# Weights over time in a decay cross attention, a shared PSUM bank, and an output weight in three bf16 parts

**Profiler page.** One profiled execution on the slowest core, in us unless ns is written; L12 is line 12 of the kernel. 1 busy time (PEld: TensorE's weight loads), 2 busy tenths in 40 slices (PEclk: granted clock), 3 DMA queues, 4 the chain that ended last, 5 costly groups with the idle time before them and its releaser, 6 DMA issues.

```text
span 2331.9 us, 32604 instructions
## 1 busy us (share of the span) xinstructions
PE 1938.6 (83%) x11224; PEld 1429.3 (61%) x11224; DVE 1505.2 (65%) x2666; ACT 1117.3 (48%) x2556; POOL 969.4 (42%) x691
## 2 busy tenths in 40 slices
PE   6677698786699894799999999967888779977999
PEld 5111176345699772577777777756777655544888
DVE  5698824566544474566666666549999957756443
ACT  4444322342223255655555555546667536633443
POOL 2699901120100141244544445459999930012221
PEclk9688898798899997899999999979999989998999
DMA  4111001002000502000000000000000020000000
GB/s 151 40 32 32 0 1 55 19 16 108 19 0 0 217 1 93 1 1 1 1 1 1 1 1 1 1 18 1 1 1 1 26 74 1 1 1 0 6 8 8
DMA packets 20864, 54.76 MB, mean 23 GB/s; under 512 B 8319, under 2 KB 13608, under 8 KB 18424
## 3 DMA queue, kind: packets, MB, share of 16 engines
q1 hardware_dynamic: 20728, 53.01, 6.7%
HBM read 44.61 MB, written 1.05 MB: 20 GB/s over the span
## 4 chain that ended last, share of the span: by engine, by line
PE 45%; DVE 22%; issue 11%; ACT 10%; POOL 10%; SPq 1%; DMA 0%; DVEq 0%; POOLq 0%; ACTq 0%
POOL sbuf L1225 4%; DVE sbuf L2223 3%; PE psum L4136 3%; PE psum L4078 3%; DVE sbuf L2909 3%; PE psum L3459 2%; POOL sbuf L1233 2%; ACT sbuf L1812 2%; DVE psum L3044 2%; PE psum L4126 2%; PE psum L4562 1%; PE psum L4583 1%; PE psum L4569 1%; POOL sbuf L1091 1%; DVE sbuf L2901 1%
## 5 line engine op out<-in xcount | busy, mean ns | idle before, releaser
L1225 POOL TENSOR_TENSOR sbuf<-sbuf 128x1035 f32<-128x1035 f32 x128 | 248.3, 1969 | 0.9 <-ACT sbuf L1880 0.9
L4209 PE MATMUL psum<-sbuf 128*128 128x128 f32 (+1 forms) x1024 | 145.5, 293 | 57.8 <-ACT sbuf L1889 41.7
L1889 ACT ACTIVATE sbuf<-sbuf 128x1001 f32<-128x1001 f32 (+1 forms) x128 | 141.6, 1139 | 102.1 <-DVE sbuf L3052 66.1
L4209 PEld LDWEIGHTS psum<-sbuf 128*128 128x128 f32 (+1 forms) x1024 | 127.4, 154 | 79.7 <-ACT sbuf L1889 57.6
L1187 POOL TENSOR_TENSOR sbuf<-sbuf 128x512 f32<-128x512 f32 x64 | 69.6, 1088 | 230.4 <-DVE sbuf L2926 210.4
L1091 POOL TENSOR_TENSOR sbuf<-sbuf 128x1024 f32<-128x1024 f32 x64 | 149.9, 2354 | 16.0 <-DVE sbuf L2223 15.2
L2223 DVE TENSOR_TENSOR_SCAN sbuf<-psum,sbuf 128x1024 f32<-128x1024 f32 x64 | 144.7, 2278 | 13.7 <-ACT psum L1346 7.0
L3407 PE MATMUL psum<-sbuf 96*128 96x512 bf16 x256 | 84.9, 444 | 73.7 <-DVE sbuf L2223 33.6
L4078 PE MATMUL psum<-sbuf 128*128 128x512 f32 x256 | 123.6, 606 | 17.4 <-DVE sbuf L2888 17.4
L3044 DVE SCALAR_TENSOR_TENSOR psum<-sbuf,psum 128x1024 f32<-128x1024 f32 (+1 forms) x96 | 122.3, 1274 | 15.4 <-PE psum L4199 8.2
L4136 PE MATMUL psum<-sbuf 128*128 128x256 f32 x512 | 126.6, 392 | 4.9 <-POOL sbuf L1195 4.9
(11 more groups left out here) (923 smaller groups left out, 5170.5 us busy)
## 6 DMA issues: line engine op xcount, KB each, us to landing
sbuf<-sbuf SPq DMA_DIRECT2D x42, 128.0 KB, 2.4
sbuf<-w_gu_d SPq DMA_DIRECT2D x1, 4096.0 KB, 13.9
sbuf<-w_p_d SPq DMA_DIRECT2D x1, 4096.0 KB, 25.3
sbuf<-w_qkv_d SPq DMA_DIRECT2D x3, 768.0 KB, 4.2
sbuf<-w_e_d SPq DMA_DIRECT2D x1, 2048.0 KB, 7.4
sbuf<-w_dn_d SPq DMA_DIRECT2D x1, 2048.0 KB, 16.5
sbuf<-w_q_d SPq DMA_DIRECT2D x1, 2048.0 KB, 7.9
sbuf<-w_qx_d SPq DMA_DIRECT2D x1, 2048.0 KB, 12.4
```

What stands on the lines that cost most here:

```text
L1225: pool.tensor_tensor(P_r[g % 7][:, :, :], rows.unsqueeze(2).to_broadcast([128, 23, 45]), cols.unsqueeze(1).to_broadcast([128, 23, 45]), AL ...
L1889: act.activation(Q_r[g % 6][:, 0:w], Q_r[g % 6][:, 0:w], ACT.Silu, scale=q8_p[n % 2][:, h:h + 1]).then_inc(silu_done, 1)
L4209: last = pe.matmul(Gps[0:m, c, :], Q_r[g % 6][:, 128 * c:128 * c + m], ident[:, :], start=h == 0 and c % 4 == 0, stop=h == 7, skip_group_c ...
```

**Old kernel.**

| | before |
|---|---|
| time, median of 3 runs | 2336.82 us (2336.46 to 2338.69) |
| profiled execution: its time, its span | 2333.7 us, 2331.9 us |
| busy: PE, VectorE, ScalarE, GpSimd | 83%, 65%, 48%, 42% of the span |
| chain of waits, by engine | PE 45%, VectorE 22%, issue 11%, ScalarE 10%, GpSimd 10% |
| stretch 377 to 427 us (most of L0x) | PE busy 30.06 us, VectorE 24.05 us, granted clock 0.66 |
| stretch 680 to 790 us (L1's feed-forward) | PE busy 108.00 us, GpSimd 0 us, granted clock 1.00 |
| stretch 960 to 1520 us (most of L2x) | PE busy 512.71 us, VectorE 356.33, ScalarE 322.31, GpSimd 261.22, granted clock 0.99 |

**Computes.**

```python
# L0x: non-local block (input1 = normalised x, input2 = context)
p = softmax(theta(input2) @ phi(input1));  t = p @ g(input1)
h = relu(layernorm(t) * gamma + beta)      # over both axes of t
out = out_w @ h + out_b + input2

# L1x: decay attention on the context kv; Z = normalised x
K = sigmoid(decay);  xin = kv @ W_in.T + b_in
s_t = K * s_(t-1) + xin_t                  # scan over 128 steps
summary = mean over t of (s_t @ W_out.T + b_out)   # one row a batch
out = layernorm(Z + summary) * gamma + beta

# L2x, its end only: catq is rounded to fp8 (e4m3) values, held in f32
out = (catq @ wproj.T) * (proj_in_scale * proj_w_scale)
```

**Change tried.** Three stages change. In L0x, phi and values of every pair use one half each of one PSUM bank, the second output tile gets a bank of its own, and the order of the four pairs' work on each engine is new (transposes of the next pair ahead of this pair's sums). In L1x, the mean of the scanned states is a weighted sum over time of the context: the weights (1 + K + ... + K^(127-t)) / 128 come from one scan of 128 steps, and 17 matmuls by that one column, two small projections and a bias give all 8 summary rows; this is done within L0x. The stage itself spreads the rows with 8 matmuls and normalises. In L2x, the output weight is split by GpSimd, during L1's feed-forward, into three bf16 parts whose sum is the f32 weight, the quantised output is written as bf16, and each f32 matmul becomes three bf16 ones. Weight loads are placed earlier where the new places in SBUF allow.

```diff
 def L0x_front(i):                                    # TensorE
-    if i > 1:
-        pe.wait_ge(vc_done, i - 1)
+    if i > 0:
+        pe.wait_ge(vc_done, i)
...
 def L0x_pv(i):
-        pe.wait_ge(resid_done, L0x_start['resid'] + 2 * i)
...
+def L1x_context():
+    for c in range(2):
+        for s in range(8):
+            pe.matmul(L1x_pc[:, 8*c+s:8*c+s+1], ctx[:, s, 128*c:128*c+128], L1x_w[:, :], start=True, stop=True)
+    pe.matmul(L1x_pc[:, 16:17], ones[:, :], L1x_w[:, :], start=True, stop=True).then_inc(context_done, 1)
...
 for i in range(4):
+    L0x_pv(i)
     if i < 3:
-        L0x_scores(i + 1)
-    L0x_pTr(i)
+        L0x_pTr(i + 1)
+    L0x_sums(i)
     if i < 2:
-        L0x_front(i + 2)
+        L0x_scores(i + 2)
+    if i < 1:
+        L0x_front(i + 3)
     if i > 0:
         L0x_out(i - 1)
-    L0x_pv(i)
-    L0x_sums(i)
+    if i == 2:
+        L1x_context()
+    if i == 3:
+        L1x_input()
+        L1x_output()
...
+for s in range(8):
+    pe.matmul(L1x_s[:, s, :], L1x_sel[0:8, s, :], L1x_rows[0:8, :], start=True, stop=True).then_inc(spread_done, 1)

+def L1x_kernel():                                    # VectorE
+    dve.tensor_scalar(L1x_rate[:, :], ones[:, :], dec[:, 0:1], None, ALU.mult)
+    dve.tensor_tensor_scan(L1x_powers[:, :], L1x_rate[:, :], ones[:, :], 0.0, ALU.mult, ALU.add)
+    dve.tensor_tensor(L1x_picked[:, :], L1x_powers[:, :], L1x_anti[:, :], ALU.mult)
+    dve.tensor_reduce(L1x_wraw[:, :], L1x_picked[:, :], AX.X, ALU.add)
+    dve.tensor_scalar(L1x_w[:, :], L1x_wraw[:, :], 1.0 / 128.0, None, ALU.mult)
...
+L1x_stats(0, 4)
+L1x_stats(4, 8)
+for q in range(4):
+    L1x_add(2 * q)
+    L1x_add(2 * q + 1)
+    L1x_moments(2 * q, 2 * q + 2)
+L1x_gamma(0)
+L1x_gamma(1)
+L1x_resid(0)
+L1x_resid(1)
...
+for n in range(2, 8):           # behind the first normalisation of L1's feed-forward
+    L1x_gamma(n)
+for n in range(2, 8):
+    L1x_resid(n)

+def L2x_split(q):                                    # GpSimd, 8 parts of 128 x 1024
+    pool.tensor_copy(w_p3[0][:, part, :], p_raw[q % 2][:, :, :])
+    pool.tensor_tensor(p_raw[q % 2], p_raw[q % 2], w_p3[0][:, part, :], ALU.subtract)
+    pool.tensor_copy(w_p3[1][:, part, :], p_raw[q % 2][:, :, :])
+    pool.tensor_tensor(p_raw[q % 2], p_raw[q % 2], w_p3[1][:, part, :], ALU.subtract)
+    pool.tensor_copy(w_p3[2][:, part, :], p_raw[q % 2][:, :, :])
...
 def L2x_cat(i):
-    pool.tensor_tensor(cat[:, :, :], cat[:, :, :], omagic[:, :, :], ALU.subtract).then_inc(cat_done, 1)
+    pool.tensor_tensor(cat16[:, :, :], cat[:, :, :], omagic[:, :, :], ALU.subtract).then_inc(cat_done, 1)

 def L2x_proj(i):                                     # TensorE
     for h in range(4):
-        last = pe.matmul(L2x_out[:, :], cat[:, h, :], w_p2[:, 4*(i%8)+h, :], ...)
+        for p in range(3):
+            last = pe.matmul(L2x_out[:, :], cat16[:, h, :], w_p3[p][:, 4*(i%8)+h, :], ...)
```

More of the change, by code:

```diff
@@ L369, in build_program @@
         L0x_pth = view(psum, 0, [1024])
-        L0x_pph = [view(psum, 512 * p, [256]) for p in range(2)]
-        L0x_pg = [view(psum, 256 + 512 * p, [2, 2, 64]) for p in range(2)]
+        L0x_pph = view(psum, 0, [256])
+        L0x_pg = view(psum, 256, [2, 2, 64])
         L0x_ps = view(psum, 1024, [4, 256])
@@ L415, in build_program @@
         w_dn1 = view(sbuf, 26568, [8, 2, 256])
[L416 to L425, removed]
+        w_gt1 = view(sbuf, 13700, [2, 7])
+        b_gt1 = view(sbuf, 13714, [7])
+        bi1 = view(sbuf, 13721, [7])
+        w_i1 = view(sbuf, 36844, [2, 256])
+        w_oo1 = view(sbuf, 37356, [2, 256])
+        b_i1 = view(sbuf, 37868, [2])
+        b_oo1 = view(sbuf, 37870, [256])
+        gam1 = view(sbuf, 38126, [256])
+        bet1 = view(sbuf, 38382, [256])
+        dec = view(sbuf, 38638, [1])
+        L1x_anti = view(sbuf, 35640, [128])
+        L1x_rate = view(sbuf, 35768, [128])
+        L1x_powers = view(sbuf, 35896, [128])
+        L1x_picked = view(sbuf, 36024, [128])
+        L1x_wraw = view(sbuf, 36152, [1])
+        L1x_w = view(sbuf, 36153, [1])
+        L1x_c = view(sbuf, 36154, [17])
+        L1x_bw = view(sbuf, 36171, [2])
+        L1x_m = view(sbuf, 36173, [2, 8])
+        L1x_rows = view(sbuf, 36189, [256])
+        L1x_bn = view(sbuf, 36445, [16, 6])
+        L1x_mv = view(sbuf, 36541, [16, 2])
+        L1x_lnv = view(sbuf, 36573, [16])
+        L1x_r = view(sbuf, 36589, [16])
+        L1x_sel = view(sbuf, 38892, [8, 128])
+        L1x_y = view(sbuf, 30700, [8, 256])
+        L1x_pc = view(psum, 0, [17])
+        L1x_pm = view(psum, 32, [2, 8])
+        L1x_prow = view(psum, 64, [256])
+        L1x_s = view(psum, 0, [8, 256])
         w_qkv2 = view(sbuf, 7424, [2, 768])
@@ L446, in build_program @@
         w_qx2 = view(sbuf, 22472, [2, 2048])
[L447 to L450, removed]
+        w_k2 = view(sbuf, 14274, [2, 1024])
+        w_v2 = view(sbuf, 16322, [2, 1024])
+        w_kv2 = view(sbuf, 26568, [2, 2048])
+        p_raw = [view(sbuf, 11520 + 1024 * p, [4, 256]) for p in range(2)]
+        w_p3 = [view(sbuf, 30664 + 4096 * p, [32, 256], BF16) for p in range(3)]
+        cat16 = view(sbuf, 43040, [4, 128], BF16)
         insc = view(sbuf, 42952, [4, 2])
@@ L465, in build_program @@
         L2a_table = view(sbuf, 9472, [2, 8, 128])
[L466 to L481, removed]
+        L2a_P = [view(sbuf, 46152 + 1024 * a, [8, 128]) for a in range(2)]
+        L2a_PT = [view(sbuf, 48200 + 1024 * a, [8, 128]) for a in range(2)]
+        L2a_v = [view(sbuf, 50248 + 512 * p, [8, 64]) for p in range(2)]
+        L2a_unT = view(sbuf, 51272, [2, 128])
+        L2a_qT = view(sbuf, 51528, [2, 128])
+        L2a_kM = view(sbuf, 51784, [2, 2, 128])
+        L2a_aoT = view(sbuf, 52296, [2, 128])
+        L2a_rec = view(sbuf, 52552, [2, 128])
+        L2a_ones = view(sbuf, 52808, [64])
+        L2a_bn = view(sbuf, 52872, [8, 6])
+        L2a_mv = view(sbuf, 52920, [8, 2])
+        L2a_lnv = view(sbuf, 52936, [8])
+        L2a_r = view(sbuf, 52944, [8])
+        L2a_mx = [view(sbuf, 52952 + 8 * a, [8]) for a in range(2)]
+        L2a_mask2 = view(sbuf, 52968, [2])
+        L2a_u = view(sbuf, 44040, [256])
         L2a_S = view(psum, 0, [4, 2, 2, 128])
@@ L671, in build_program @@
                      'cat': 3, 'sq': 8, 'sum': 4, 'ln': 4, 'factor': 2, 'prod': 12, 'bias': 4, 'silu': 12, 'proj': 8, 'resid': 4, 'const': 4}
[L672 to L676, removed]
+        L1x_start = {'decay': 64, 'bn': 16, 'stats': 16, 'lnvar': 6, 'rstd': 6, 'ysum': 32, 'prod': 16, 'xr': 8, 'resid': 12}
@@ new lines, in build_program @@
+        L2a_start = {'const': 8, 'factor': 6, 'bn': 32, 'stats': 32, 'lnvar': 12, 'rstd': 12, 'u': 16, 'uT': 4, 'unT': 4, 'qTc': 1, 'kTc': 4, 'v': 4,
+                     'vc': 4, 'score': 4, 'prod': 24, 'max': 8, 'sub': 8, 'exp': 8, 'pT': 8, 'pTc': 8, 'o': 4, 'recip': 4, 'norm': 12, 'proj': 12,
+                     'resid': 20}
+        L2x_start = {'const': 9, 'scaled': 2, 'sums': 4, 'centred': 5, 'bn': 40, 'stats': 40, 'ln': 8, 'factor': 7, 'u': 24, 'uT': 12, 'unT': 12,
+                     'ratio': 4, 'clip': 2, 'expo': 4, 'magic': 4, 'sum': 8, 'q': 1, 'k': 8, 'v': 12, 'sq': 12, 'ss': 4, 'lnvar': 14, 'rstd': 14,
@@ L778, in build_program @@
         L1f_w_loaded = stack.enter_context(nc.semaphore('L1f_w_loaded'))
[L779 to L782, removed]
+        anti_done = stack.enter_context(nc.semaphore('anti_done'))
+        mask_done = stack.enter_context(nc.semaphore('mask_done'))
+        prep_done = stack.enter_context(nc.semaphore('prep_done'))
+        context_done = stack.enter_context(nc.semaphore('context_done'))
+        states_done = stack.enter_context(nc.semaphore('states_done'))
+        summary_done = stack.enter_context(nc.semaphore('summary_done'))
+        spread_done = stack.enter_context(nc.semaphore('spread_done'))
         L1x_w_loaded = stack.enter_context(nc.semaphore('L1x_w_loaded'))
@@ L914, in _ @@
             sp.dma_start(b_gt0[:, :], b_gt0_d.to_broadcast([128, 8])).then_inc(L0f_w_loaded, 16)
+            sp.wait_ge(xr_done, 4)
+            sp.dma_start(dec[:, :], dec_d.to_broadcast([128, 1])).then_inc(L1x_w_loaded, 16)
+            sp.dma_start(b_i1[:, :], b_i1_d).then_inc(L1x_w_loaded, 16)
+            sp.dma_start(w_i1[:, :, :], w_i1_d).then_inc(L1x_w_loaded, 16)
+            sp.dma_start(w_oo1[:, :, :], w_oo1_d).then_inc(L1x_w_loaded, 16)
+            sp.dma_start(b_oo1[:, :], b_oo1_d.to_broadcast([128, 256])).then_inc(L1x_w_loaded, 16)
+            sp.dma_start(gam1[:, :], gam1_d.to_broadcast([128, 256])).then_inc(L1x_w_loaded, 16)
+            sp.dma_start(bet1[:, :], bet1_d.to_broadcast([128, 256])).then_inc(L1x_w_loaded, 16)
             sp.wait_ge(L0x_w_loaded, 240)
@@ L944, in _ @@
             sp.dma_start(bi1[:, :], bi1_d.to_broadcast([128, 7])).then_inc(L1f_w_loaded, 16)
[L947 to L950, removed]
+            sp.dma_start(w_dn1[:, :, :, :], w_dn1_d).then_inc(L1f_w_loaded, 16)
+            sp.wait_ge(L1a_w_loaded, 32)
```

(181 more changed lines are left out.)

240 lines of the change are left out of this document (36 added, 204 removed).

**Forecast.** All three stages were taken to lie on the path: L1x bound by short dependent steps, mostly VectorE, L2x's turns by TensorE, L0x by waits between engines. 2336.8 - 35 - 24 - 7 + 4 = 2275 us, range 2255 to 2300.

**Outcome.** The edit saved 2.6% of the run time.

| | before | after |
|---|---|---|
| time, median of 4 runs each | 2336.64 us (2329.79 to 2338.69) | 2274.49 us (2270.21 to 2279.39) |
| ratio | | 0.974 (95% interval 0.9706 to 0.9773) |
| span of the profiled execution | 2331.9 us | 2277.6 us |

The forecast was 2275 us. Executions of one kernel differ by up to 9 us in this table, so the two traces are compared by stage. A stage begins at VectorE's first statistics of it in the trace; its length runs to the next such start.

The account below looks back on a forecast made before the run.

Parts of the forecast that it names:

- 35 were forecast: L1x: moving its summaries into L0x was to save about 35 us of the stage's 53.8 us.
- what stays at 18 us: L1x: statistics, additions, and gamma and residual for two tiles, with the ScalarE steps, were to take some 18 us.
- The 12 operations of six tiles: L1x: the other six tiles' operations, 6 us, were to hide behind the first matmuls of the feed-forward.
- The step on L0x: L0x: earlier transposes save about 12 us, context sums and small projections give back about 5; saved 7 us.
- The step on L2x: L2x: TensorE's output projection falls from 1.73 to about 1.35 us, saving 0.38 us a turn, 24 us over 64 turns.
- the feared 0.3 us for a bf16 matmul: L2x: exposed weight loads make each turn 1.9 us longer, L2x 120 us, total about 2422 us; chance of slower 0.03.
- The 4 us put back: Allowance of 4 us: GpSimd's split may slow VectorE beside it, and TensorE's clock may be lower after a lighter stage.

**Why the prediction came true in its sum and not in its steps.**

The forecast was 62 us faster, 2275 us; 2274.5 was measured (ratio 0.974, 0.9706 to 0.9773). That the sum came out is in good part luck. By stage, the two traces give the change 41.5 + 14.6 - 3.0 - 4.4 = 48.7 us, 13 less than forecast: L1x gave 41.5 us where 35 were forecast, L2x 14.6 for 24, L0x a loss of 3.0 for a gain of 7. The rest of the difference came from elsewhere: 5.6 us from stages that the change does not touch, and 7.8 us because the medians lie 62.1 us apart and the two profiled executions 54.3. Executions differ by as much ahead of the changed stages: L0x began between 361.0 and 368.1 us in the traces of the kernel before, the changed kernel and its four variants.

The main cause of the outcome is L1x: 53.0 us became 11.5. Before, VectorE worked 43.4 of the 53.0 us, scanning every projected channel of every batch over 128 steps and normalising two batches at a time in a loop. Because the mean over time of the scan is linear in the context, one scan of 128 steps gives weights, and the summaries are eight rows. With these weights and summaries computed at the start of L1x instead of within L0x, the kernel took 2274.47 us, the same as the change, and L1x was still some 30 us shorter than before: the smaller computation and the unrolled normalisation are the gain, not the place of the work. VectorE's rows of one turn before, from its first operation on a projected context (L2568) to its first addition of a summary (L2600) and on to the next turn, show how the time was divided:

```profile
581.13 0.61 DVE L2568 TENSOR_SCALAR sbuf<-psum,sbuf 128x128 f32<-128x128 f32 x2
...
586.53 0.42 DVE L2600 TENSOR_TENSOR sbuf<-psum,sbuf 128x256 f32<-128x256 f32 x1 [1.32 <-PE psum L3769]
...
593.75 0.35 DVE L2568 TENSOR_SCALAR sbuf<-psum,sbuf 128x128 f32<-128x128 f32 x1
```

The summaries took 5.4 us of this turn and the normalisation 7.2. Over the stage that is some 21 and 32 us; the new way, with the summaries computed at the start of L1x, it is some 12 and, in the changed kernel, 11.5 us. So, as an estimate from these rows, about two thirds of the 30 us lie in the normalisation and one third in the summaries; no run changes one of them alone.

The forecast said 35 us; it costed what stays at 18 us, where 11.5 were measured. VectorE's operations run back to back (four statistics took 1.41 us, where 0.42 us each was counted), and ScalarE's steps hide behind them. The 12 operations of six tiles that were to hide in L1's feed-forward did: without the split of the weight that stage took 182.0 us, against 182.6 before.

**The step on L0x failed.** The new order of the pairs was to save 12 us and the preparation of the summaries put in there to cost 5, so 7 saved; L0x grew by 3.0. With the preparation taken out again it was 9.0 us shorter than before the change and 12.0 shorter than with it. Part of both is the granted clock, which was 0.73 in that run, 0.69 before and 0.66 in the changed kernel: 3.1 of the 12.0 us were there before any work that differs between the two. So the preparation cost 9 to 12 us, and the new order saved 6 to 9. The preparation was mis-sized most: the context sums are 32 matmul records of one column, each of which still loads 128 columns of weights, 6.98 us on TensorE at a granted clock of 0.50, in front of the last pair's matmuls; VectorE's 128-step weights (2.3 us) and two projections (1.87 us each) stand in the path as well.

**The step on L2x failed as "24 us over 64 turns".** The forecast was that TensorE is the longest part of each turn's cycle of waits, so that a shorter output projection shortens all 64 turns. The term itself was right: the projection fell from 1.73 to 1.31 us and the turn it was read from by 0.41 us, against a forecast of 0.38, and the feared 0.3 us for a bf16 matmul did not come (twelve took 1.31 us). But it was counted for every turn, after reading one. In four of the eight turns of most batches VectorE also quantises the next batch's input, and the cycle of waits then runs through VectorE and ScalarE alone. Here is the chain of the kernel before in such a turn (start, duration, work), where no TensorE row stands; L2897 and L2901 are the quantisation's:

```profile
1340.65 0.96 DVE sbuf L2909
...
1344.12 1.25 ACT sbuf L1812 x7
...
1345.49 0.41 DVE sbuf L2897
...
1345.92 1.02 DVE sbuf L2901
...
1349.69 0.95 DVE sbuf L2909
```

The turn is 9.04 us (1340.65 to 1349.69), and in the kernel after the same:

```profile
1298.43 0.95 DVE sbuf L2925
...
1301.90 1.25 ACT sbuf L1844 x7
...
1303.27 0.41 DVE sbuf L2913
...
1303.70 1.03 DVE sbuf L2917
...
1307.48 0.95 DVE sbuf L2925
```

So the shorter projection shows only where TensorE is in the cycle: the other four turns of those batches, and the last batch, which has nothing to quantise. The first batch, with turns of up to 14.6 us, gained 0.3 us. L2x gained 14.6 us. With the quantisation of all batches but the first left out, seven of eight turns from the second batch on are 8.20 us with the bf16 projection and 8.61 with the f32 one, and the projection is worth 25.7 us, about the size forecast. With the f32 projection alone put back, L2x took 636.6 us and the kernel 2290.77.

The quantisation's own work is not all of it. In the turns of 9.04 us its clip on VectorE takes 1.01 us beside a GpSimd multiplication, and 0.29 us without one; another operation takes 0.70 us instead of 0.29. Without these waits such a turn would take about 7.9 us of VectorE and ScalarE, an estimate from these rows, less than the 8.20 us of the others. Whether the projection would then have paid in all turns stays open, as no run removed the waits and kept the quantisation.

**The 4 us put back for GpSimd's split beside VectorE and for a lower clock** came as 4.4 us in L1's feed-forward. The first cause named was right: without the split that stage takes 182.0 instead of 187.0 us. Small VectorE operations wait until GpSimd's subtraction ends, 2.06 us instead of 0.16, and these lie in the gating of the experts, whose results TensorE's work needs: in the stage's first 78 us TensorE was busy for 70.8 us with the split and for 75.7 without it. The clock was no cause there (0.98 in this stage before and after). That the size fitted is luck, as the 4 us were worked out from no row.

The stages that the change does not touch were 5.6 us shorter in the profiled execution. L2's feed-forward, 4.5 us of it, ran at a higher granted clock at its two ends (0.88 against 0.84 over its first 98 us, 0.94 against 0.88 over its last stretch). The change does not explain that: the stage took 386.1 us before, 381.6 in the changed kernel, and between 381.8 and 387.4 in the four variants that keep the rest of the change.

**What to carry to other kernels.**

In a pipelined loop, read the chain of waits in each kind of turn, above all in turns that carry extra work for the next block; a saving on one engine counts only in those turns whose cycle passes through it. Work moved into another stage is not free just because that stage waits a lot: lay it out in the engine's order there and count what stands in front of what. A matmul with one moving column still cost its whole weight load here (0.22 us for 128 columns). And before a sum that came out is taken for a good forecast, compare it stage by stage.

**What the runs showed of the hardware.**

- A bf16 matmul of 256 columns took 0.109 us in a row of twelve; an f32 matmul of the same size, two records of 0.216 us, took 0.43. The Trainium skill, "FP8 and Floating Point Precision", section "TensorE Precision Notes", counts four passes for true FP32; the rows agree: 1.73 us for four f32 matmuls is 4 x 4 x 0.108.
- A one-column f32 matmul record came every 0.22 us (32 in 6.98 us), its weight loads filled that time (6.90 us), at a granted clock of 0.50 and with TensorE busy all through; in the run with the preparation in L1x, 32 took 5.44 us at a granted clock of 0.66.
- GpSimd's subtraction of 128 x 1024 f32 minus bf16 took 2.13 us and its cast to bf16 1.04 us, and tiny VectorE operations took as long as what was left of the subtraction: 2.06 and 2.10 us with two SBUF inputs, 1.94 us with one and a scalar a partition. In L2x a VectorE clip of 128 x 256 to bf16 took 1.01 us beside GpSimd's 128 x 512 multiplication and 0.29 us in the first batch, with GpSimd waiting.
